# Layer 0 of a two-layer graph network: (Ax)W + (A1)b in the place of A(xW + b)

## The edit

Layer 0 is computed in the other order. x is loaded once, in rows, is split by ScalarE (high) and VectorE (low) into xs, and is the stationary operand (128 x 128); the edges of a chunk move, 512 rows at a time. The result is the transposed sum (Ax)^T in two banks of PSUM. When a group's chunks are done, ScalarE and VectorE split it into agg_hi and agg_lo, and `transform` multiplies it by W in three passes and adds the row counts times b in two more. The row counts are made on GpSimd: ScalarE writes the edges of each product and own chunk as bytes into one of two flags buffers, GpSimd adds them as 32-bit words (four counts in each), folds two halves, and VectorE turns the bytes to f32. ScalarE therefore also copies the tiles whose degrees it does not count. x needs no room in the raw slots, so the first four chunks of adjacency are issued among the loads of x. The transposed x is no input any more. Some items of the order move by a place or two. The DMA scratch is made smaller, which frees memory on chip.

```diff
         ones = sb("ones", [P, P], F32)
-        counted_edges = sb("counted_edges", [P, GT, CW], mybir.dt.uint8)
+        flags = sb("flags", [P, 2, GT, CW], U8)
+        rows_even = sb("rows_even", [P, 2, CW // 4], I32)
+        rows_own = sb("rows_own", [P, 2, QW // 4], I32)
+        w0_hi = sb("w0_hi", [P, KT, F], F32R)
+        w0_lo = sb("w0_lo", [P, KT, F], F32R)
+        b0_hi = sb("b0_hi", [P, F], F32R)
+        b0_lo = sb("b0_lo", [P, F], F32R)
+        agg_hi = sb("agg_hi", [P, KT, CW], F32R)
...
         at = sb0("at", [P, AT, GT, CW], F32R)
         own_at = sb0("own_at", [P, DT, QW], F32R)
         y = sb0("y", [P, DT - GT, F], F32)
         tT_hi = sb0("tT_hi", [P, KT, QW], F32R)
         tT_lo = sb0("tT_lo", [P, KT, QW], F32R)
-        sb0("fill_y", [P, QT, F], F32)
+        rows_f = sb0("rows_f", [P, CW], F32R)
...
-            return words.rearrange("p (k w) -> p k w", k=KT)
+        x_late = sc[:].rearrange("p e n -> p (e n)").rearrange("p (t f) -> p t f", f=F)
+
+        def x_part(a, e):
+
+            return xk[:, a:e, :] if e <= DT + QT else x_late[:, a - DT:e - DT, :]
+
+        X_PARTS = [(GT * g, GT * (g + 1)) for g in range(DG)] + [(DT, DT + QT), (DT + QT, DT + GT)]
+        X_PARTS += [(GT * g, GT * (g + 1)) for g in range(DG + 1, GROUPS)]
+
...
@@ -392,11 +402,20 @@
         @block.sync
         def _(sp):
             sp.dma_start(table_i[:, 0, :], ptr[None, :]).then_inc(ptr_loaded, 16)
-            sp.dma_start(w0f, W0.rearrange("(k p) f -> p k f", p=P)).then_inc(w0_loaded, 16)
-            for g in range(GROUPS):
-                sp.dma_start(xt_in(g), x_t[g]).then_inc(xt_loaded[g], 16)
-                if g == 0:
+
+            def load_x(g):
+                for j in x_parts_of(g):
+                    a, e = X_PARTS[j]
+                    sp.dma_start(x_part(a, e), x[g, :, a - GT * g:e - GT * g, :]).then_inc(x_loaded[j], 16)
+
+            for n in range(RAW):
+                load_x(n)
+                sp.dma_start(raw[:, n], adj_t[0, n]).then_inc(raw_loaded[n], 16)
+                if n == 0:
+                    sp.dma_start(w0f, W0.rearrange("(k p) f -> p k f", p=P)).then_inc(w0_loaded, 16)
                     sp.dma_start(b0b[:], b0[None, :].to_broadcast((P, F))).then_inc(b0_loaded, 16)
+            for g in range(RAW, GROUPS):
+                load_x(g)
             for w, dram in ((wq_in, Wq), (wk_in, Wk), (wv_in, Wv)):
...
@@ -406,22 +425,15 @@
             sp.wait_ge(branch_ready, 1)
             flag = sp.value_load(irregular[0:1, 0:1], min_val=0, max_val=1)
             with sp.If(flag == 0):
-                for n, (kind, r, g) in enumerate(STREAM):
-                    if n >= RAW:
-                        sp.wait_ge(*load_wait(n))
-                    else:
-
-                        sp.wait_ge(xt_lo_ready, GROUPS // RAW * (n + 1))
+                for n in range(RAW, len(STREAM)):
+                    kind, r, g = STREAM[n]
+                    sp.wait_ge(*load_wait(n))
                     slot = raw[:, n % RAW]
-                    if n == X_AT:
-                        for group in LARGE:
-                            sp.dma_start(xk[:, GT * group:GT * (group + 1), :], x[group]).then_inc(x_loaded, 16)
                     if n in INSIDE_AT:
...
+                words = flags[:, (added[0] // 2) % 2].bitcast(I32)
                 for h in range(2):
-                    t = GT * g + 2 * h
-                    pool.wait_ge(hsum_ready, 2 * g + h + 1)
-                    pool.wait_ge(hid_hi_ready, 2 * g + h + 1)
-                    nc.gpsimd.tensor_tensor(hid[:, t:t + 2, F:2 * F], hsum[:, g % 2, 2 * h:2 * h + 2, :],
-                                            hid[:, t:t + 2, 0:F].bitcast(F32), ALU.subtract).then_inc(hid_lo_ready, 1)
+                    if added[0]:
+                        pool.wait_ge(rows_step, added[0])
+                    nc.gpsimd.tensor_tensor(rows, rows, words[:, 2 * h:2 * h + 2, 0:rows.shape[-1]],
+                                            ALU.add).then_inc(rows_step, 1)
+                    added[0] += 1
+
+            def fold_rows(rows):
+                pool.wait_ge(rows_step, added[0])
+                nc.gpsimd.tensor_tensor(rows[:, 0], rows[:, 0], rows[:, 1], ALU.add).then_inc(rows_folded, 1)
+
+            def clear_rows(rows, folded):
+                pool.wait_ge(rows_ready, folded)
+                nc.gpsimd.memset(rows, 0).then_inc(rows_zeroed, 1)
+                pool.wait_ge(rows_zeroed, folded + 1)
...
-                for r in range(DG - 1):
-                    power(xmean, rstd, GT * r, GT * (r + 1), var_ready, GT * (r + 1), rstd_ready)
-                power(xmean, rstd, DT - GT, DT, var_ready, DT, rstd_ready)
-                keys_low(0)
-                keys_low(1)
+                for n, item in enumerate(STREAM):
+                    kind, r, g = item
+                    if item == ("product", DG - 1, 0):
+                        clear_rows(rows_even[:], 1)
+                    if item == ("product", DG - 2, 0):
+                        clear_rows(rows_odd, 2)
+                    if item == ("own", DG, DG + 2):
+                        keys_low(0)
+                        keys_low(1)
+                    if kind == "product":
+                        add_flags(COUNTED.index(n), rows_odd if r in (1, 2) else rows_even[:])
+                        if g == GROUPS - 1:
+                            fold_rows(rows_odd if r in (1, 2) else rows_even[:])
+                    if kind == "own":
+                        add_flags(COUNTED.index(n), rows_own[:])
+                        if g == GROUPS - 1:
+                            fold_rows(rows_own[:])
+                    if item == ("product", 2, 2):
+                        power(xmean, rstd, 0, GT, var_ready, GT, rstd_ready)
+                    if item == ("product", 2, 3):
+                        power(xmean, rstd, GT, 2 * GT, var_ready, 2 * GT, rstd_ready)
+                    if item == ("product", DG - 1, DG + 1):
+                        power(xmean, rstd, 2 * GT, 3 * GT, var_ready, 3 * GT, rstd_ready)
+                    if item == ("own", DG, DG):
+                        power(xmean, rstd, DT - GT, DT, var_ready, DT, rstd_ready)
...
@@ -589,29 +644,13 @@
                     nc.tensor.matmul(ps[:, bank, 0:moving.shape[-1]], stationary, moving, start=True, stop=True)
 
             pe.wait_ge(ident_ready, 1)
-            keep_busy(O_BANK, ident[:], ident[:], 12)
-
-            def hidden(g):
-                if g == 0:
-                    pe.wait_ge(w0_split, 2)
-                pe.wait_ge(xt_lo_ready, g + 1)
-                if g >= 2:
-                    pe.wait_ge(hsum_ready, 2 * (g - 1))
-                for q in range(GT):
-                    bank, col = hid_bank(g, q)
-                    product(ps[:, bank, col:col + F], hi_lo_passes((xT_hi, xT_lo), (w0_hi, w0_lo)),
-                            lambda xt, k: xt[:, g % 2, k, q * P:(q + 1) * P],
-                            lambda w, k: w[:, k, :]).then_inc(hid_done, 1)
-
-            for g in range(GROUPS):
-                hidden(g)
+            keep_busy(O_BANK, ident[:], ident[:], 18)
 
             def weight_products():
 
...
 
-            def layer0_products(k, bank, g):
-
+            def aggregate(k, bank, g):
+
+                if k == g:
+                    pe.wait_ge(x_lo_ready, x_parts_of(g)[-1] + 1)
                 pe.wait_ge(at_ready, k + 1)
                 for q in range(GT):
-                    for t in range(GT):
-                        for half in range(2):
+                    for f in range(KT):
+                        for part in range(2):
                             last = nc.tensor.matmul(
-                                ps[:, bank + t // 2, (t % 2) * F:(t % 2 + 1) * F],
-                                at[:, k % AT, q, t * P:(t + 1) * P],
-                                hid[:, GT * g + q, half * F:(half + 1) * F],
-                                start=(g == 0 and q == 0 and t % 2 == 0 and half == 0),
-                                stop=(g == GROUPS - 1 and q == GT - 1 and half == 1), skip_group_check=True)
+                                ps[:, bank + f, :], xs[:, GT * g + q, part * F + f * P:part * F + (f + 1) * P],
+                                at[:, k % AT, q, :],
+                                start=(g == 0 and q == 0 and part == 0),
+                                stop=(g == GROUPS - 1 and q == GT - 1 and part == 1), skip_group_check=True)
                 last.then_inc(at_used, 1)
+
+            def transform(n, bank, tiles, ready):
+
+                if n == 0:
+                    pe.wait_ge(w0_split, 2)
+                    pe.wait_ge(b0_split, 2)
+                pe.wait_ge(agg_lo_ready, ready)
+                pe.wait_ge(rows_ready, n + 1)
+                for t in range(tiles):
+                    rows = slice(t * P, (t + 1) * P)
+                    out_ = ps[:, bank + t // 2, (t % 2) * F:(t % 2 + 1) * F]
```

(217 more changed lines are left out.)

144 lines of the change are left out of this document (60 added, 84 removed).

## The computation

```python
def _L0_gnn_ref(input_features, adj, W, b):
    A = (adj != 0).astype(input_features.dtype)
    hidden = input_features @ W + b
    deg = jnp.sum(A, axis=0)
    return A @ hidden / deg[:, None]

def _L1_gnn_ref(x, b, edge_encoding, ptr, Wq, bq, Wk, bk, Wv, bv):
    graph_id = jnp.searchsorted(ptr, jnp.arange(n), side='right') - 1
    mask = graph_id[:, None] == graph_id[None, :]
    query, key, value = x @ Wq.T + bq, x @ Wk.T + bk, x @ Wv.T + bv
    a = jnp.where(mask, query @ key.T * scale, 0.0)
    scores = (a + b + edge_encoding) * jnp.where(mask, 1.0, -1000000.0)
    softmax = jax.nn.softmax(scores, axis=-1) * mask
    return softmax @ value

x = _layernorm(x + _L0_gnn_ref(x, adj, L0_gnn_W, L0_gnn_b), axis=-1)
x = _layernorm(x + _L1_gnn_ref(x, adj, adj, ptr, Wq, bq, Wk, bk, Wv, bv), axis=-1)
```

## Baseline

| | |
|---|---|
| time, median of 3 (range) | 270.03 us (269.41 to 275.19) |
| profiled execution, span of the slowest core | 265.0 us (cores 256.5 to 265.0) |
| busy PE / PEld / DVE / ACT / POOL | 232.7 / 226.9 / 163.0 / 146.9 / 53.2 us |
| DMA | 71.67 MB, mean 270 GB/s |
| chain that ended last | PE 39%, DMA 24%, DVE 21%, ACT 9%, POOL 3%, issue 2% |

### One profiled run, no edit

How to read it: one execution, slowest core, us unless ns; L and a number is a source line. 1 busy time by engine, 2 the same in 40 slices (tenths; PEclk the granted TensorE clock), 3 DMA queues, 4 the chain that set the end, 5 groups by cost and what they waited for, 6 DMA issues and landing times.

```text
span 265.0 us, 4601 instructions; the slowest of 8 cores (256.5 to 265.0 us)
## 1 busy us (share of the span) xinstructions
PE 232.7 (88%) x1782; PEld 226.9 (86%) x1782; DVE 163.0 (62%) x287; ACT 146.9 (55%) x375; POOL 53.2 (20%) x58
## 2 busy tenths in 40 slices
PE   7399999999999999999399999988793996779980
PEld 7498999999999999999399998988793996679970
DVE  2359797335541671334448896577575965998754
ACT  2347628914996572498876458252621679258410
POOL 1039999100000000000003300003014300660011
PEclk9779999999979999999979999999998899999797
DMA  5999999999999979999999998999699559930001
GB/s 115 287 335 291 272 314 334 333 341 352 314 315 324 339 244 331 315 335 338 346 346 341 319 343 324 331 329 331 247 295 294 184 141 249 333 142 1 2 28 61
DMA packets 14878, 71.67 MB, mean 270 GB/s; under 512 B 1922, under 2 KB 5250, under 8 KB 7810
## 3 DMA queue, kind: packets, MB, share of 16 engines
q1 hardware_dynamic: 14850, 71.31, 82.5%
HBM read 70.78 MB, written 0.52 MB: 269 GB/s over the span
## 4 chain that ended last, share of the span: by engine, by line
PE 39%; DMA 24%; DVE 21%; ACT 9%; POOL 3%; issue 2%; SPq 1%; DVEq 0%; POOLq 0%; ACTq 0%
PE ps L638 19%; DMA raw<-in_adj_t 16%; PE ps L582 10%; ACT counted_edges L962 6%; DMA raw<-in_adj_own 5%; PE ps L654 3%; DVE least L1193 3%; DMA raw<-in_x_t 2%; DVE xk L1210 2%; PE ps L589 2%; DVE at L1132 2%; DVE xk L1230 2%; DVE raw L1181 2%; DVE xT_lo L1124 2%; DVE xstats L1213 2%
## 5 line engine op out<-in xcount | busy, mean ns | idle before, releaser
L638 PE MATMUL ps<-hid,at 128*128 128x256 f32 x1024 | 126.0, 285 | 7.9 <-DVE at L1132 7.7
L638 PEld LDWEIGHTS ps<-hid,at 128*128 128x128 f32 x1024 | 124.7, 194 | 8.9 <-issue 4.7
L1132 DVE TENSOR_SCALAR at<-raw 128x2048 fp32r<-128x2048 f32 x32 | 40.9, 1277 | 41.8 <-DMA raw<-in_adj_t 32.6
L962 ACT ACTIVATE counted_edges<-raw 128x512 uint8<-128x512 f32 x66 | 40.8, 620 | 28.4 <-DVE raw L1181 28.0
L962 ACT ACTIVATE counted_edges<-at 128x512 uint8<-128x512 f32 x72 | 44.6, 621 | 19.9 <-DVE at L1132 19.1
L524 POOL TENSOR_TENSOR rstd<-xmean,consts 128x4 f32<-128x4 f32 (+1 forms) x5 | 3.7, 733 | 161.3 <-DVE xmean L1216 161.3
L487 POOL TENSOR_TENSOR hid<-hsum,hid 128x512 fp32r<-128x512 f32 x16 | 29.6, 1886 | 16.0 <-ACT hid L930 16.0
L1181 DVE TENSOR_SCALAR raw<-raw 128x2048 f32<-128x2048 f32 (+1 forms) x17 | 20.3, 1192 | 12.6 <-DMA raw<-in_adj_t 12.4
L654 PE MATMUL ps<-hid,own_at 128*128 128x256 f32 x128 | 18.8, 313 | 4.2 <-DVE own_at L1176 4.2
L654 PEld LDWEIGHTS ps<-hid,own_at 128*128 128x128 f32 x128 | 18.2, 220 | 4.4 <-DVE own_at L1176 4.4
L582 PE MATMUL ps<-w_hi,xT_hi 128*128 128x256 f32 x64 | 14.5, 310 | 4.8 <-DVE xT_lo L1124 4.7
(11 more groups left out here) (178 smaller groups left out, 304.5 us busy)
## 6 DMA issues: line engine op xcount, KB each, us to landing
raw<-in_adj_t SPq DMA_DIRECT2D x49, 1024.0 KB, 10.4
raw<-in_adj_own SPq DMA_DIRECT2D x6, 1024.0 KB, 12.6
raw<-in_x_t SPq DMA_DIRECT2D x8, 512.0 KB, 10.2
raw<-in_adj_t SPq DMA_DIRECT2D x6, 512.0 KB, 8.7
xk<-in_x SPq DMA_DIRECT2D x4, 512.0 KB, 6.6
sc<-in_adj_own SPq DMA_DIRECT2D x4, 512.0 KB, 9.9
out<-y SPq DMA_DIRECT2D x2, 256.0 KB, 2.7
w_in<-in_W SPq DMA_DIRECT2D x1, 256.0 KB, 3.1
```

Source lines behind the costliest of these rows:

```text
L638: last = nc.tensor.matmul(ps[:, bank + t // 2, (t % 2) * F:(t % 2 + 1) * F], at[:, k % AT, q, t * P:(t + 1) * P], hid[:, GT * g + q, half ...
L962: last = nc.scalar.activation(counted_edges[:, q, :], edges[:, q, :], ACT.Copy, accum_out=degp[:, GT * g + q, r:r + 1])
L1132: ts(at[:, k % AT], raw[:, n % RAW], 0.0, None, ALU.not_equal).then_inc(at_ready, 1)
```

## Timing with the edit

New time over old: 1.0507, so slower.

The changed kernel takes 285.95 us (median of 5 runs, 284.09 to 292.62) where the kernel before took 270.5 us beside it. The ratio is 1.0507, with a 95% interval of 1.0445 to 1.0568: 5% slower, or 14 us, where 259 us were forecast.

What follows compares the result with a forecast made beforehand. DMA and TensorE were taken to share the limit up to about 200 us. Sum: 270 - 7 (bytes) - 6 (start) + 2 (own rows) + 1 (new waits) = 260; earlier norms might give 1 or 2 more: 259 us, range 250 to 269.

Steps and rivals of the forecast that it cites:

- a gain of 6 us: TensorE, layer 0: 144 transform matmuls replace 192 hidden-row matmuls of 256 columns at 123 ns each, saving 6 us.
- The term of 2 us: Stretch from 200 us on: the own rows' transform and its split add about 2 us.
- The start: First 45 us: DMA at 321 instead of 276 GB/s carries 2 MB more, gaining 6 us.
- Bytes: Loads of x: 4.2 MB less and 1.8 MB more, 2.4 MB net, gaining 7 us at some 330 GB/s.
- the 11 us of the forecast: Whole kernel: the forecast fall in time, from 270 to 259 us.
- up to 10 us: TensorE's products: 512 matmuls of 512 columns cost no more than 1,024 of 256, by estimate up to 10 us less.
- strongest way to the other side: Four group ends: ScalarE's in-order waits hold buffers, TensorE and loads stall 5 us each, 275 us; slower at all: 0.10.
- The price of 30 us for ScalarE's copies: ScalarE: 12 more product chunks copied whole, about 2.5 us each, 30 us on 147 busy in 265.
- 75 forecast: GpSimd: 80 adds of 256 words take 75 us, off the path while that stays under a chunk's time.

## Afterwards

### Why the prediction was wrong

**The main cause.** In the new order of layer 0 the multiplication by W comes after a group's last adjacency chunk and not before its first. The last product, the copy of the sums to a high part, the subtraction for the low part, the transform and the residual now follow one another, and norm, keys, softmax and own rows hang behind. With GpSimd's subtractions for the keys held back (see below) the ratio to the kernel before was 1.035; taking out the split, the transforms and b besides, with all else kept, brought it to 0.987, 13 us less (10 to 16 by the intervals). In the traces of these two kernels (medians over the cores) the last product of the last group ended 3.8 us earlier, the residual of the last group started 8.4 us earlier and that of the own rows 13.1 us earlier. So some 4 us arose at the ends of the first three groups, 5 us between the last product and its residual, and 4 us at the own rows. With one tile left of each transform and all splits and waits kept, the changed kernel went from 1.051 to 1.029, 6 us. The last group and the own rows show it directly. First TensorE's weight loads and VectorE in the changed kernel's timeline on its slowest core, then its chain of waits (start, microseconds, what):

```profile
200.64 1.29 DVE L1226 TENSOR_TENSOR agg_lo<-ps,agg_hi 128x512 fp32r<-128x512 f32 x2 [1.48 <-ACT agg_hi L992]
...
202.32 2.09 PEld L710 LDWEIGHTS ps<-own_at,xs 128*128 128x128 f32 x16
...
208.43 1.66 DVE L1301 SCALAR_TENSOR_TENSOR xk<-ps,rdeg,xk 128x256 f32<-128x256 f32 x4 [5.11 <-PE ps L699]
```

```profile
204.62 0.71 PE ps L697 x6
205.56 0.71 PE ps L697 x6
206.50 0.72 PE ps L697 x6
207.45 0.72 PE ps L697 x6
208.43 1.66 DVE xk L1301 x4
...
237.80 0.69 DVE raw L1275 x3
...
239.01 0.29 DVE rows_f L1234
...
239.44 1.62 PE ps L697 x6
...
241.49 1.16 PE ps L697 x6
242.97 0.88 DVE xk L1301 x2
```

TensorE's product ended at 200.0 us; it had score products and one own chunk (line 710) queued ahead of the transform, which ran from 204.5 to 208.4 us, and VectorE stood idle for 5.11 us in front of the residual. In the kernel before, on its slowest core, the residual followed the last product at once:

```profile
190.35 4.10 PE L638 MATMUL ps<-hid,at 128*128 128x256 f32 x32 [1.44 <-DVE at L1132]
...
194.57 1.66 DVE L1210 SCALAR_TENSOR_TENSOR xk<-ps,rdeg,xk 128x256 f32<-128x256 f32 x4
```

In the medians over the cores that gap grew from 0.2 to 8.5 us (193.6 to 193.8 us before, 196.5 to 205.0 after). For the own rows the gap between the last degree count and the residual grew from 0.5 to 4.6 us.

**The step that failed.** The prediction set the transforms against the hidden rows as throughput, 144 matmuls of 256 columns for 192, a gain of 6 us, and booked 2 us of latency for the own rows alone. The throughput was right: the hidden rows had kept TensorE busy for 25.5 us and the transforms did for 19.5 (medians over the cores). But the 192 matmuls had run in the first 38 us, ahead of all products, and of the 144 the last 48 stand where all else waits. The term of 2 us should have been about 13: 4 at the own rows, 5 at the last group, which the prediction put at nothing, and 4 at the three group ends before. The profile of the kernel before had the evidence: the hidden rows were at the start of the span, and in the tail nothing stood between the last product and its residual.

**A cost that the prediction did not have.** The norm of the last group, now later, met GpSimd's two subtractions for the keys. In the changed kernel they ran beside it on all eight cores, and it took 5.75 us. In the kernel before six of eight cores had it in 1.4 us, one in 2.3 and one in 5.4. Holding the subtractions back until the norm was done, and nothing else, brought the ratio from 1.051 to 1.035, 4 us (2 to 7 by the intervals), and the norm to 1.71 us.

**The start: 6 us that never came.** The prediction took the slow first 45 us (276 GB/s) for a wait of the adjacency loads on raw slots, and gave 2 MB more to the new order. Both kernels had moved 12.5 MB at 45 us (12.54 before and 12.51 after, medians over the cores). TensorE starts its first product 25 us earlier, at 11.4 us, but the fifth chunk's load stands behind the last x and the weights, and was issued at 30.3 us. Its product ended at 49.6 us, 6 us ahead of the kernel before and not 25, which is the gain in bytes of the next paragraph and no second one.

**Bytes: right, but not kept.** 2.4 MB less were loaded and the last product of group 0 ended 6.4 us earlier, near the forecast 7 us. This lead did not reach the end. Even with the transforms and their splits taken out and GpSimd's subtractions held back, the eighth product of group 3 ended at 193.2 us, against 193.6 in the kernel before, and the time was 1.3% below the kernel before, 3.5 us (1 to 6 by the interval), not the 11 us of the forecast.

The traced execution of the kernel before was a quick one (265.0 us on its slowest core, 265.8 to 270.5 in others), so leads over it look some 2 us too small by the end. But two steps in the other kernel's trace use up most of the lead, and both have an item of VectorE's queue in a new place. It made the edges (the 0/1 values) of group 3's sixth chunk 4.7 us ahead of the kernel before (173.2 against 177.9 us) and those of the seventh only 1.2 us ahead (181.5 against 182.7): between the two it now does the residual of group 2, which stood ahead of both. And the residual of group 3 now stands behind the edges of a chunk of the own rows, (4,5), and waits for their load with them, where the kernel before did it during that wait. Of 3.0 us of lead at these edges (196.5 against 199.4) 1.1 us were left at the end of the norm (203.4 against 204.5). The old places were not tried, so what these moves cost in all is not shown.

**512 columns moving: right for a chunk, nothing in the sum.** A chunk of products back to back took 7.29 us / 2 = 3.65 us after, and 3.85 us before, in these two rows of the chains of waits (after, then before):

```profile
76.86 7.29 PE ps L679 x32
```

```profile
82.25 3.85 PE ps L638 x32
```

That is 6 us over 32 chunks, inside the "up to 10 us" of the forecast. But the products together kept TensorE busy as long as before (126.5 us after, 127.0 before, medians over the cores), for some chunks behind a wait ran at half the clock. The fifth chunk of the slowest core came behind 9.08 us of idle time, its 16 matmuls took 5.3 us, and the granted clock around its start was 0.50, the lower of the two levels (1.2 GHz). TensorE's timeline, then the window from 41.1 to 47.7 us (length; busy PE, PEld, DVE, ACT, POOL; clock, DMA share, GB/s):

```profile
44.86 11.39 PE L679 MATMUL ps<-at,xs 128*128 128x512 f32 x43 [9.08 <-DVE at L1257]
```

```profile
41.10:47.70 6.60, 2.84 (x7) 2.29 (x8) 2.90 (x3) 2.95 (x6) 0.60 (x1) 0.50 1.00 330
```

**ScalarE and GpSimd.** The prediction's strongest way to the other side was ScalarE holding buffers at four group ends, 5 us each, for 275 us. Some 4 us at the first three ends and 5 at the last did come, with the transforms; whether ScalarE's queue or TensorE's own work made those of the first three was not separated. The price of 30 us for ScalarE's copies was near (26.9 us), but cutting the copies to 4 bytes a tile, on top of cutting GpSimd's adds, changed the ratio from 1.042 to 1.039, no more than the noise. GpSimd's 80 adds took 73 us (75 forecast); cutting them to 2 words each brought 1.051 to 1.042, about 2 us, with overlapping intervals. They are a small part at most.

Together: the changed kernel is 14 us slower than the kernel before. Holding the subtractions back gives 4 us, taking the transforms and splits out besides gives 13, and the kernel that is left is 3.5 us faster than the one before.

### What to carry to other kernels

Moving a matmul from in front of a reduction to behind it can cost no TensorE time and still cost the whole latency of evict, split, multiply and evict again, once for each place where the reduction's end is what the rest waits for. So count the work of a reordered product by where it stands in the chain, and first of all at the last group. And when a chain shifts in time, look at what its operations will now run beside: a short VectorE operation on the path should not meet a long GpSimd one that can wait.

### What the runs showed of the hardware

An f32 tensor_scalar of VectorE and an f32 tensor_tensor of GpSimd took turns here and did not run side by side. Two of the norm's four operations, 400 to 402 ns each in the kernel before, took up to 2,424 ns beside GpSimd subtractions of 2,382 to 2,389 ns, and with the subtractions held back the four took 1.71 us together. The Trainium skill, page "SBUF — State Buffer", section "Who interferes with whom", says that a VectorE instruction in a 2-port perf mode and a GpSimd instruction exclude each other for the whole instruction of the one that came first. This trace agrees: on the slowest core the first subtraction started at 213.96 us and the norm's third operation at 214.07 us, and the latter ended 0.1 us behind it. Which mode VectorE was in no trace shows. The prediction had taken GpSimd to be harmless while it was off the path.

On the slowest core of the changed kernel TensorE went idle at 35.8 us. Its granted clock fell to 0.50 (1.2 GHz) at 41 us, and was still there when the products went on at 44.9 us: their first chunk took 5.3 us, where chunks back to back at the full clock (2.4 GHz) took 3.65 us each.
